# A fused attention and feed-forward layer on eight cores: v projected in the attention stage, x normalised on ScalarE, the grid index taken from PSUM, reciprocal deviations by a power on GpSimd

**Profiler page.** One profiled execution on the slowest core, in us unless ns is written; L12 is line 12 of the kernel. 1 busy time (PEld: TensorE's weight loads), 2 busy tenths in 40 slices (PEclk: granted clock), 3 DMA queues, 4 the chain that ended last, 5 costly groups with the idle time before them and its releaser, 6 DMA issues.

```text
span 954.0 us, 17914 instructions; the slowest of 8 cores (931.0 to 954.0 us)
## 1 busy us (share of the span) xinstructions
PE 784.6 (82%) x5808; PEld 380.9 (40%) x5808; DVE 743.4 (78%) x965; ACT 563.9 (59%) x817; POOL 347.7 (36%) x263
## 2 busy tenths in 40 slices
PE   0898898888715566856888899998999989999898
PEld 0344344444414455322333344443434434444343
DVE  2494788888659894729999798899997998999722
ACT  1587788888735564634666566575564665656300
POOL 1131332333286431337665533243332433333100
PEclk9998999999955555979999999999999999999999
DMA  8964244431469722984433432332423415233791
GB/s 176 193 101 111 66 112 100 96 85 45 80 106 150 136 70 56 163 160 153 126 119 121 137 118 78 111 122 78 155 67 100 132 57 166 78 118 91 204 333 71
DMA packets 80955, 113.09 MB, mean 119 GB/s; under 512 B 7744, under 2 KB 56896, under 8 KB 80608
## 3 DMA queue, kind: packets, MB, share of 16 engines
q1 hardware_dynamic: 62768, 83.48, 28.5%
q0 software_dynamic: 15072, 25.23, 18.3%
q10 hardware_dynamic: 3024, 3.24, 1.0%
HBM read 116.15 MB, written 29.39 MB: 153 GB/s over the span
## 4 chain that ended last, share of the span: by engine, by line
PE 21%; DVE 18%; DMA 10%; issue 7%; ACT 3%; DVEq 1%; POOL 0%; SPq 0%; ACTq 0%; POOLq 0%
PE PA L895 11%; DVE ghi L927 6%; PE PB L870 6%; DVE hq L967 5%; DVE hm L974 4%; DMA out<-xe 4%; PE PT L880 4%; DMA res<-xe 3%; DMA xe<-res 2%; ACT ghi L1015 2%; DVE att L981 2%; ACT att L1021 1%; DVE yq L931 1%; DVE xe L940 1%; DVE yo L959 1%
## 5 line engine op out<-in xcount | busy, mean ns | idle before, releaser
L1041 POOL TENSOR_TENSOR ghi<-ghi,glo 128x512 f32<-128x512 f32 x128 | 171.7, 1342 | 262.2 <-ACT ghi L1015 262.2
L870 PE MATMUL PB<-xnT,w1t 128*128 128x512 bf16 x1024 | 245.0, 383 | 4.9 <-DVE hq L967 3.3
L997 ACT ACTIVATE ix<-hq 128x512 int16<-128x512 int32 x128 | 80.7, 630 | 202.1 <-DVE hq L967 202.0
L927 DVE SCALAR_TENSOR_TENSOR ghi<-hm,ghi 128x512 f32<-128x512 f32 x128 | 146.5, 1145 | 18.0 <-POOL ghi L1041 18.0
L870 PEld LDWEIGHTS PB<-xnT,w1t 128*128 128x128 bf16 x1024 | 100.8, 99 | 129.8 <-issue 12.8
L895 PE MATMUL PA<-w2t,hidA 128*128 128x512 bf16 x512 | 124.9, 385 | 7.4 <-DVE yo L959 4.9
L327 POOL TENSOR_TENSOR sv<-sv,bmean 128x1024 f32<-128x1024 f32 (+1 forms) x33 | 62.0, 1895 | 180.3 <-DVE bvar L374 180.3
L967 DVE TENSOR_SCALAR hq<-PB,b1s 128x512 int32<-128x512 f32 x128 | 95.4, 745 | 24.1 <-PE PB L870 23.6
L931 DVE SCALAR_TENSOR_TENSOR yq<-glo,ghi 128x512 int32<-128x512 f32 x128 | 90.4, 706 | 13.3
L974 DVE SCALAR_TENSOR_TENSOR hm<-ix,hq 128x512 f32<-128x512 int16 x128 | 93.4, 730 | 0.0
L1015 ACT ACTIVATE ghi<-ix,c 128x512 f32<-128x512 int16 x128 | 90.4, 706 | 0.0
(11 more groups left out here) (108 smaller groups left out, 1116.5 us busy)
## 6 DMA issues: line engine op xcount, KB each, us to landing
w2t<-w2b SPq DMA_DIRECT2D x100, 256.0 KB, 2.9
xr<-xm SPq DMA_DIRECT2D x16, 512.0 KB, 8.4
w2b<-w POOLq DMA_DIRECT2D x16, 512.0 KB, 7.2
w1t<-w POOLq DMA_DIRECT2D x8, 1024.0 KB, 19.1
xe<-xm SPq DMA_DIRECT2D x32, 256.0 KB, 2.9
res<-xe SPq DMA_DIRECT2D x32, 256.0 KB, 2.5
w2big<-w2b SPq DMA_DIRECT2D x14, 512.0 KB, 11.9
vw<-v_s SPq DMA_DIRECT2D x32, 192.0 KB, 3.6
```

The costliest lines, as they stand in the source:

```text
L870: ins = pe.matmul(ps1(g), w1t[:, (i // 4) * 4096 + kc * 512 + (i % 4) * 128:(i // 4) * 4096 + kc * 512 + (i % 4 + 1) * 128], xnT[:, kc * T ...
L927: vraw.step(v.scalar_tensor_tensor(ghi[g % 3][:], hm[g % 3][:], 4.0, ghi[g % 3][:], ALU.mult, ALU.mult))
L997: a.activation(ix[g % 3][:], hq[g % 3][:], AF.Copy, bias=-63.0 / 128.0, scale=1.0 / 64.0).then_inc(f_ix, 1)
L1041: gp.tensor_tensor(ghi[g % 3][:], ghi[g % 3][:], glo[g % 3][:], ALU.subtract).then_inc(f_dg, 1)
```

**Old kernel.**

| what | value |
|---|---|
| time, median of 3 runs | 952.42 us (950.39 to 953.54) |
| the profiled execution's own time | 955.57 us, span 954.0 us |
| spans of the 8 cores | 931.0 to 954.0 us |
| TensorE busy | 784.6 us (82%) |
| VectorE busy | 743.4 us (78%) |
| ScalarE busy | 563.9 us (59%) |
| GpSimd busy | 347.7 us (36%) |
| first q unit starts | 29.76 us |
| first v unit starts | 61.66 us |
| a q unit of one tile, and of the next | 166.05 us and 179.22 us |
| first score matmuls (attention stage) | 265.08 us |
| first w1 matmuls of the critical chain (feed-forward stage) | 376.96 us |

**Task.**

```python
xn = layernorm(x)                              # [4, 4096, 1024]
q, k = ln(silu(xn @ Wq)), ln(silu(xn @ Wk))    # 16 heads of 64, ln over a head
v  = silu(xn @ Wv)
wp = silu(xn @ Wwin + bwin)                    # 32 columns: width and sharpness per head
width, sharp = sigmoid(wp[:16]) * 8 + 0.5, sigmoid(wp[16:]) * 9.5 + 0.5
scores = q . k over a window of 17 neighbours, / 8
attn = softmax(scores - (1 - sigmoid((width - |w - 8|) * sharp)) * 10000)
a = silu((attn @ v_window) @ Wout)
h = round(xn @ w1 + b1, 1/256)                 # 4096 columns
g = piecewise linear GELU of h on a grid of 1/4, rounded to 1/256
out = x + a + round(g @ w2 + b2, 1/256)
```

**Change tried.** The v units leave the projection stage; in the attention stage v_unit makes one per tile, two ahead, in a single PSUM slot, ScalarE takes a tanh of it and VectorE multiplies. Scores have one PSUM slot instead of two, the mask buffer two instead of three. The projection's units are then one q and one k unit per tile, with the window projection as a unit of its own before the last tile. The x rows are scaled and shifted by an activation on ScalarE, by 256 times the reciprocal deviation, so every product of xn is 256 times as large. GpSimd computes both kinds of reciprocal deviation by ALU.pow with -0.5, in place of ScalarE's Sqrt and VectorE's reciprocal. In the feed-forward stage ScalarE computes the grid index ix straight from PSUM, and VectorE the remainder hm straight from PSUM; the quantised copy hq is gone. Two of the eight w1 blocks are loaded in the attention stage instead of four, since Wv now stays in the place of two others. The diff, cut to its core:

```diff
+        units = [(0, t) for t in range(4)] + [(1, t) for t in range(4)]
+        units += [(p, t) for t in range(4, 15) for p in range(2)]
+        units += [(2, 0), (0, 15), (1, 15), (1, 16)]
+        NU = len(units)
+        UW = units.index((2, 0))
+        lns = [i for i in range(NU) if i != UW]
...
+                def x_root(t):
+                    np_ = rows_of(t)
+                    gp.wait_ge(x_mv, t + 1)
+                    if t >= 2:
+                        gp.wait_ge(x_n, t - 1)
+                    gp.tensor_tensor(xrs[t % 2][0:np_, :], xsd[t % 2][0:np_, :], cmh[0:np_, :], ALU.pow).then_inc(x_sd, 1)
...
+                    gp.wait_ge(p_mean, b + 1)
...
+                        gp.wait_ge(p_sq, ln_of[u] + 1)
                         m = bmean[b % 2][0:np_, 16 * k:16 * k + 16]
                         gp.tensor_tensor(s, s, m.unsqueeze(2).broadcast_to([np_, H, D]), ALU.subtract).then_inc(p_c, 1)
+                    np_, w = (128, 32) if b < 16 else (16, 16)
+                    gp.wait_ge(p_var, b + 1)
+                    if b >= 2:
+                        gp.wait_ge(p_n, 2 * b - 2)
+                    gp.tensor_tensor(brs[b % 2][0:np_, 0:w], bvar[b % 2][0:np_, 0:w], cmh[0:np_, :].broadcast_to([np_, w]),
+                                     ALU.pow).then_inc(p_sd, 1)
+                    if b + 4 <= 16:
+                        x_root(b + 4)
                     if b >= 1:
                         gp.dma_start(out=w2b[(b - 1) * 256:b * 256, :], in_=w2[(b - 1) * 256:b * 256, :]
                                      ).then_inc(s_w2b, 16)
...
+                def x_scale(t):
                     np_ = rows_of(t)
                     v.wait_ge(x_sd, t + 1)
-                    vraw.step(v.reciprocal(xrs[t % 2][0:np_, :], xsd[t % 2][0:np_, :]))
                     if t >= 2:
-                        v.wait_ge(t_tr, ev_x[t - 2] + 1)
-                    vraw.join(v)
-                    v.tensor_scalar(xn[t % 2][0:np_, :], xr[t % 3][0:np_, :], xst[t % 2][0:np_, 12:13],
-                                    xrs[t % 2][0:np_, :], ALU.subtract, ALU.mult).then_inc(x_n, 1)
+                        v.wait_ge(x_n, t - 1)
+                    v.scalar_tensor_tensor(xnb[t % 2][0:np_, :], xst[t % 2][0:np_, 12:13], -1.0, xrs[t % 2][0:np_, :],
+                                           ALU.mult, ALU.mult).then_inc(x_bc, 1)
...
+                    if i == UW + 1:
+                        v.wait_ge(p_mm, UW + 1)
+                        v.scalar_tensor_tensor(wtmp[:, 0:512].rearrange("p (t w) -> p t w", w=2 * H),
+                                               slot(UW)[:, 0:512].rearrange("p (t w) -> p t w", w=2 * H), 1.0 / 256.0,
+                                               bwb[:].unsqueeze(1).broadcast_to([128, NT, 2 * H]), ALU.mult, ALU.add
+                                               ).then_inc(w_in, 1)
...
-                th = wtmp[:, 512:1024].rearrange("p (t w c a) -> p w t c a", t=NT, w=2, a=2)
-                v.wait_ge(w_th, 1)
...
+                def x_norm(t):
                     np_ = rows_of(t)
-                    a.wait_ge(x_mv, t + 1)
+                    a.wait_ge(x_bc, t + 1)
                     if t >= 2:
-                        a.wait_ge(x_n, t - 1)
-                    a.activation(xsd[t % 2][0:np_, :], xst[t % 2][0:np_, 13:14], AF.Sqrt, bias=cep[0:np_, :],
-                                 scale=1.0).then_inc(x_sd, 1)
+                        a.wait_ge(t_tr, ev_x[t - 2] + 1)
+                    a.activation(xn[t % 2][0:np_, :], xr[t % 3][0:np_, :], AF.Identity, bias=xnb[t % 2][0:np_, :],
+                                 scale=xrs[t % 2][0:np_, :]).then_inc(x_n, 1)
...
-                        else:
-                            if t >= 2:
-                                a.wait_ge(v_st[t % 2], 16 * (t // 2))
-                            a.activation(vst[t % 2][0:np_, :].rearrange("p (a c d) -> p c a d", a=2, d=D),
-                                         slot(i)[0:np_, :].rearrange("p (c a d) -> p c a d", a=2, d=D),
-                                         AF.Silu).then_inc(p_silu, 1)
...
-                    if i - 1 in ends:
-                        b = ends[i - 1]
-                        np_, w = (128, 32) if b < 16 else (16, 16)
-                        a.wait_ge(p_var, b + 1)
-                        a.activation(bsd[b % 2][0:np_, 0:w], bvar[b % 2][0:np_, 0:w], AF.Sqrt, bias=cep[0:np_, :],
-                                     scale=1.0).then_inc(p_sd, 1)
...
                         ins.then_inc(p_mm, 1)
-                    if i == NU:
+                    if i == UW:
                         pe.wait_ge(s_wwin, 16)
-                        pe.wait_ge(p_silu, 48)
+                        pe.wait_ge(t_cp, ev_x[15] + 1)
                         for tt in range(NT):
                             for kc in range(EC):
-                                ins = pe.matmul(PB[:, tt * 32:(tt + 1) * 32], xnT[:, kc * T + tt * 128:kc * T + (tt + 1) * 128],
...
+        W1POS = (2, 3, 0, 1, 4, 5, 6, 7)
...
-        dm = [at("dm%d" % i, WORK + 12288 + 3072 * i, [128, 768], F32) for i in range(3)]
...
-                    if n >= 3:
-                        gp.wait_ge(c_lg, n - 2)
+                    if n >= 2:
+                        gp.wait_ge(c_lg, n - 1)
...
-                    if n in (1, 3, 5, 7):
-                        w1_load(gp, n // 2)
+                    gp.tensor_tensor(hj(dm[n % 2]), hj(dm[n % 2]), over_j(nshp[:, hs]), ALU.mult).then_inc(c_arg, 1)
+                    if n in (2, 5):
+                        w1_load(gp, n // 3)
...
+                def v_silu(x):
+                    np_ = 128 if x else 16
+                    v.wait_ge(v_th, x + 1)
+                    if x == 2:
+                        v.wait_ge(v_halo, 32)
+                    elif x > 2:
+                        v.wait_ge(v_st[x % 2], 16 * ((x - 1) // 2))
+                    v.scalar_tensor_tensor(vst[x % 2][0:np_, :], vth[0:np_, :], 1.0, pv[0:np_, :],
+                                           ALU.add, ALU.mult).then_inc(v_out, 1)
+
+                v_silu(0)
+                v_silu(1)
...
+                def v_tanh(x):
+                    np_ = 128 if x else 16
+                    a.wait_ge(v_mm, x + 1)
+                    if x >= 1:
+                        a.wait_ge(v_out, x)
+                    a.activation(vth[0:np_, :], pv[0:np_, :], AF.Tanh, scale=1.0 / 512.0).then_inc(v_th, 1)
...
+                def v_unit(x):
+                    m = 128 if x else 16
+                    if x >= 1:
+                        pe.wait_ge(v_out, x)
+                    for kc in range(EC):
+                        lhs = xnT[:, kc * T + (x - 1) * 128:kc * T + x * 128] if x else xnhf[:, kc * 16:(kc + 1) * 16]
+                        for s in range(2):
+                            ins = pe.matmul(pv[0:m, s * 512:(s + 1) * 512], lhs,
+                                            wv[:, kc * E + s * 512:kc * E + (s + 1) * 512],
+                                            start=(kc == 0), stop=(kc == EC - 1))
+                    ins.then_inc(v_mm, 1)
+
+                pe.wait_ge(s_w[2], 16)
+                v_unit(0)
+                v_unit(1)
+                for it in range(-1, NT + 2):
...
+                    if 0 <= it and it + 2 <= NT:
+                        v_unit(it + 2)
...
                             if g >= 2:
-                                pe.wait_ge(f_hq, g - 1)
+                                pe.wait_ge(f_hm, g - 1)
...
-                    if g < NG:
-                        v.wait_ge(f_w1mm, g + 1)
-                        if g >= 3:
-                            v.wait_ge(f_act, g - 2)
-                        v.tensor_scalar(hq[g % 3][:], ps1(g), 256.0, b1s[:, i:i + 1], ALU.mult, ALU.add
-                                        ).then_inc(f_hq, 1)
                     if 2 <= g < NG + 2:
                         slope(g - 2)
-                    if 1 <= g < NG + 1:
-                        v.wait_ge(f_ix, g)
-                        v.wait_ge(f_hq, g)
-                        vraw.step(v.scalar_tensor_tensor(hm[(g - 1) % 3][:], ix[(g - 1) % 3][:], -64.0,
-                                                         hq[(g - 1) % 3][:], ALU.mult, ALU.add))
+                    if g < NG:
+                        v.wait_ge(f_ix, g + 1)
+                        vraw.join(v)
+                        v.scalar_tensor_tensor(hm[g % 3][:], ps1(g), b1s[:, i:i + 1], ix[g % 3][:],
+                                               ALU.add, ALU.subtract).then_inc(f_hm, 1)
                     if 2 <= g < NG + 2:
                         whole(g - 2)
                     if 1 <= st <= 32:
...
                     if g < NG:
-                        a.wait_ge(f_hq, g + 1)
+                        a.wait_ge(f_w1mm, g + 1)
                         if g >= 3:
                             a.wait_ge(f_yq, g - 2)
```

(113 more changed lines are left out.)

242 lines of the change are left out of this document (123 added, 119 removed).

**Estimate beforehand.** The bound was taken to differ by stage: VectorE paces projection after the change and lies on attention's path, TensorE nearly fills the later feed-forward steps. 952 - 54 + 26 - 14 - 8 = 902 us, 80% range 870 to 932.

**Outcome.** New time over old: 1.0234, so slower.

The changed kernel takes 974.36 us (973.46 to 977.86, 4 runs) against 952.98 us of the kernel before in the same runs: a ratio of 1.0234 [1.0199, 1.0269], 21 us slower and clear of the noise, where 902 us was forecast.

A forecast was written before the change was run, and what follows sets the result against it.

The forecast's parts named there:

- 54 us less: Projection stage: with v work gone, VectorE sets about 10.8 us per tile; tiles, outside v units and window projection save 54 us.
- strongest way to the other side: Slow GpSimd power keeps projection at 13 us per tile, attention at half clock adds 5 us each: about 985 us; slower 0.05.
- the other terms: Projection stage: five v units outside the 12 tiles save 17.5 us, the window projection moved between units some 8 us.
- Stage: +26 us: Attention stage: v multiply on VectorE's path adds 20 us over 16 tiles, two v units ahead of the first some 6.
- I expect full clock: Attention stage: TensorE, at half clock before, is nearly always busy with v and goes to full clock.
- I take 14 us off: First 32 feed-forward steps: without the 0.75 us hq eviction on VectorE they save 14 us instead of 25.
- this contention: First 32 feed-forward steps: six weight blocks instead of four are fetched, each casting transfer slowing the others; 14 us saved, not 25.
- Its 25 us without contention: First 32 feed-forward steps: spacing could go from 4.4 us to 3.6, a gain of 25 us before slower weight fetches.
- Only some 8 us come back: Later 96 feed-forward steps: TensorE is already about 95% busy, so dropping the hq eviction saves only some 8 us.

The follow-up runs named there:

- The 911 us: Changed kernel with add and multiply in place of GpSimd's power (root left out) and the subtraction waiting for the variance: 910.62 us, ratio 0.9512 to before.

**Why the prediction was wrong.**

The forecast was 902 us (870 to 932) and faster with 0.93; measured were 974 us (before 953 us), slower by a ratio of 1.0234 [1.0199, 1.0269].

The main cause: the v work moved into the attention stage costs it 32 us (111.9 to 143.5 us), and the room it left in the projection stage came to nothing (265.1 to 268.7 us, where 54 us less were forecast), because GpSimd's power of 128x32 values takes 5.45 us and sits in a loop with the subtraction (3.76 us), VectorE's scaling (2.36 us) and sum (1.21 us) that closes only every 13.70 us. With a multiply of 0.24 us in the power's place (which leaves the root out), all else as changed, the loop opened, the projection stage took 234.9 us and the kernel 948 us, ratio 0.9884 [0.9819, 0.9948].

Point by point:

- "VectorE then sets the pace, with small waits about 10.8 us [per tile] ... That is 54 us less." This is the step that failed. It gave GpSimd 4 to 5 us per tile, from the subtractions alone, and no time to the power, for which no row of before had a price. GpSimd was busy 9.75 us per tile, and 9.21 us of it (3.76 and 5.45) lay one after the other between VectorE's mean and its scaling. Busy times were added per engine; the loop through two engines was not.
- The prediction named a slow power, 5 us or more, as its strongest way to the other side, with TensorE at half clock in attention, priced it at 985 us and gave slower one chance in twenty. The power was as slow as that and the projection kept its 13 us per tile, but the clock was not low. That 974 us lies near 985 us is luck: the terms given there (12 tiles without their gain, 28 us, and 5 us more for each of 16 tiles, 80 us) add up to about 1010 us.
- What it had not seen at all: the change also lets GpSimd subtract as soon as the mean is there, and VectorE's two small variance steps (two operands in SBUF, 0.19 us each before) then took 1.10 and 1.62 us, ending as the subtractions end. With the cheap multiply, starting the subtraction after the variance brought a tile from 12.06 to 9.86 us and the stage to 210.4 us, 54.7 us sooner than before. That this equals the gain forecast is luck in part: 12 tiles at 9.86 instead of 13.17 us save 40 us where 28 were forecast, so the other terms (the v units outside the tiles and the window projection) brought 15 us and not 25. With the root back on ScalarE as Sqrt the same edit took the kernel from 974 to 937 us, while Sqrt with the early subtraction gained nothing clear over the power. But with the power in place the early start is right: taken away, a tile took 15.08 us instead of 13.70, and the kernel 999.5 us. So the hold is the second cause, hidden behind the first.
- The Trainium skill, GPSIMD Engine Reference, section 8, Key points, says that GpSimd shares its SBUF interfaces with VectorE and contends with VectorE instructions "in a 2-port perf mode or with two SBUF inputs". The trace agrees on the second kind: the two steps with two such inputs are held, while the sums of 1.21 us, with one, are as long beside a subtraction as elsewhere. One input alone is no safeguard, though: the normalisation of x on VectorE, with one tile as input, took 2.04 us beside a subtraction and 0.81 us without one; no row names its mode.
- "Stage: +26 us" for attention. The mechanism was right, and on the slowest core the size was short by 6: 31.6 us. The v multiply took 1.21 us per tile (1.25 forecast), and a tile went from 5.79 to 6.92 us, 17 us over the 15 tiles between the first score step and the last (20 forecast). The two v units ahead of the first tile moved its score step from 7 to 17 us after the stage's start, 10 us (6 forecast). The rest, 5 us, is mostly two tiles of over 10 us, next to waits for v rows that are now stored and read back in the same stage; that these waits are their cause is not shown. On the median of the eight cores the stage grew by 27 us. With the v work left out, the stage took 108.9 us.
- "With v it is nearly always busy and I expect full clock." It was: granted clock 0.93 against 0.50 (300 to 350 us). It bought nothing, because VectorE sets this stage (busy 97% in its steady tiles). Without the v work the clock was 0.50 and the stage 34.6 us shorter.
- "I take 14 us off" the first 32 feed-forward steps. They took 161.3 us instead of 160.6. When only the feed-forward part is changed they took 148.7 us, and with two w1 blocks more to fetch in this stage the gain goes again (158.7 us against 148.4 on the median of the eight cores); in the chain of waits, residual stores of 6 to 13 us follow each other for longer (until 437 us instead of 423). The prediction had named this contention, and mis-sized it. Its 25 us without contention were too many as well: the 4.4 us between steps hold for the last nineteen or so of them (the mean is 160.6 / 32 = 5.0 us), and these came down to 3.8 us, not 3.6.
- "Only some 8 us come back" in the later steps. They gained 16 (416.4 to 400.2 us): TensorE's busy share from 600 to 700 us went from 95.8% to 98.3% once VectorE had one pass less. The size is loose, since in the other runs with this feed-forward part the same steps took 396 to 409 us. The feed-forward part alone on the kernel before gave a ratio of 0.9762 [0.9716, 0.9809], 932.48 us.

The sum of what was measured, 3.6 + 31.6 + 0.7 - 16.2, is 19.7 us, and the two spans differ by 19.6 us.

Among the kernels that leave nothing out, moving v did not pay: with v moved, the root on ScalarE and the subtraction late the ratio to before was 0.9823 [0.9735, 0.9912], and with only the feed-forward part changed and v where it was it was 0.9762 [0.9716, 0.9809]. The 911 us need a root that costs GpSimd no more than the multiply, and no run has one.

**What to carry to other kernels.**

Work moved to an idle engine has to be priced as a link in the loop it joins, not as a share of that engine's time: write out the loop from one tile's step to the same step of the next, across engines, before adding busy times. An operation without a row of its own is priced by a run or by a range up to what would stop the gain. Look at which VectorE steps fall beside a long GpSimd step, compare their time there with their time elsewhere in the trace, and judge the order anew whenever the loop around them changes: the same early start cost 34 us with the root on ScalarE and saved 24 us with the power on GpSimd.

**What the runs showed of the hardware.**

- GpSimd's power of fp32 values took 5.45 us for 128x32, 3.90 us for 16x16 and 0.54 us for 128x1; an add or multiply by a constant in the same place took 0.24 us for 128x32 and 0.19 us for 128x1.
- VectorE's short two-operand steps beside a GpSimd subtraction of 1.88 us last until that one ends: 1.10 and 1.62 us instead of 0.19.
- A VectorE subtraction of 128x768 fp32 with two operands in SBUF took 1.87 us beside GpSimd's work on the mask, and 0.96 us without it, in both kernels.
- ScalarE normalised a 128x1024 fp32 tile in 1.24 us with Identity, scale and bias per partition; VectorE's pass before took 0.81 us with GpSimd idle and 2.04 us beside a GpSimd subtraction, 1.94 us on the mean.
- TensorE's granted clock in the attention stage (300 to 350 us) was 0.50 without the v matmuls and 0.93 with them.
- With four casting transfers of 1 MB queued, one landed after 36.6 us on the median, with six after 48.4 us; a store of 256 KB took 4 to 15 us in the chain of waits meanwhile, and 2.1 to 4.4 us once they were in.
